# A two-layer transformer on one core: both head-size-8 attentions in one run of 32 rounds, and the feed-forwards in groups of four sequences

**Profile.** One profiled execution on the slowest core, in us unless ns is written; L12 is line 12 of the kernel. 1 busy time (PEld: TensorE's weight loads), 2 busy tenths in 40 slices (PEclk: granted clock), 3 DMA queues, 4 the chain that ended last, 5 costly groups with the idle time before them and its releaser, 6 DMA issues. The chain is left out here.

```text
span 3912.8 us, 102634 instructions
## 1 busy us (share of the span) xinstructions
PE 3701.5 (95%) x39043; PEld 3236.1 (83%) x39043; DVE 2320.6 (59%) x4208; ACT 2153.9 (55%) x5452; POOL 1215.1 (31%) x1313
## 2 busy tenths in 40 slices
PE   5999979999799799999999999699999999999899
PEld 3777757887699688988888898588888888888899
DVE  3777634665355466666666666555656565656454
ACT  3777635776344455555555555355555555554444
POOL 3222031221244233333333333223222222322443
PEclk7999956999699899999999999899999999999999
DMA  4333222332100100000000000000000000000000
GB/s 105 97 91 90 76 56 66 88 85 69 37 0 0 44 1 0 0 0 0 0 0 0 0 0 0 24 4 2 2 2 2 2 2 2 2 1 1 18 20 20
DMA packets 97879, 98.63 MB, mean 25 GB/s; under 512 B 27664, under 2 KB 73104, under 8 KB 97680
## 3 DMA queue, kind: packets, MB, share of 16 engines
q1 hardware_dynamic: 94480, 94.50, 8.9%
q10 hardware_dynamic: 3200, 1.31, 0.1%
HBM read 20.76 MB, written 5.24 MB: 7 GB/s over the span
## 5 line engine op out<-in xcount | busy, mean ns | idle before, releaser
L1089 POOL TENSOR_TENSOR a_probs<-a_probs,a_rsums 128x1024 f32<-128x1024 f32 x160 | 303.6, 1898 | 751.4 <-DVE a_rsums L1187 751.4
L1109 ACT ACTIVATE a_probs<-a_scores_banks,a_negmax 128x128 f32<-128x128 f32 x1280 | 366.5, 376 | 296.7 <-DVE a_negmax L1175 296.7
L1089 POOL TENSOR_TENSOR c_probs<-c_probs,c_rsums 128x616 f32<-128x616 f32 x160 | 201.4, 1259 | 768.5 <-DVE c_rsums L1187 768.4
L1109 ACT ACTIVATE c_probs<-c_scores_banks,c_negmax 128x77 f32<-128x77 f32 x1280 | 312.0, 334 | 203.8 <-DVE c_negmax L1175 203.8
L1168 DVE COPY c_outT<-c_out_bank 128x512 f32<-128x512 f32 x160 | 110.5, 691 | 371.0 <-PE c_out_bank L1329 310.5
L1452 ACT ACTIVATE f_gate<-f_up_bank,bias 128x256 f32<-128x256 f32 x320 | 151.1, 472 | 288.5 <-PE f_up_bank L323 287.5
L1476 DVE SCALAR_TENSOR_TENSOR f_hidden<-f_up_bank,bias,f_gate 128x256 f32<-128x256 f32 x320 | 149.6, 480 | 255.2 <-ACT f_gate L1452 137.1
L1168 DVE COPY a_outT<-a_out_bank 128x512 f32<-128x512 f32 x160 | 110.6, 691 | 298.3 <-PE a_out_bank L1329 246.3
L1175 DVE TENSOR_REDUCE a_negmax<-a_scores_banks 128x4 f32<-128x512 f32 x320 | 206.1, 685 | 73.2 <-PE a_scores_banks L1230 73.2
L741 DVE TENSOR_REDUCE a_negmax<-a_scores_banks 128x8 f32<-128x1024 f32 x160 | 195.4, 1222 | 76.1 <-PE a_scores_banks L798 74.4
L323 PE MATMUL f_up_bank<-f_high,w_high 128*128 128x256 f32 x640 | 214.7, 335 | 21.7 <-DVE f_hidden L1476 14.8
(11 more groups left out here) (344 smaller groups left out, 11562.3 us busy)
## 6 DMA issues: line engine op xcount, KB each, us to landing
a_q_stack<-a_q_compact SPq DMA_DIRECT2D x96, 160.0 KB, 3.5
a_k_stack<-a_k_compact SPq DMA_DIRECT2D x96, 160.0 KB, 3.6
c_q_stack<-c_q_compact SPq DMA_DIRECT2D x96, 160.0 KB, 3.2
c_k_stack<-c_k_compact SPq DMA_DIRECT2D x96, 96.2 KB, 2.7
x_tokens<-in_x SPq DMA_DIRECT2D x16, 320.0 KB, 4.9
a_out<-a_heads SPq DMA_DIRECT2D x64, 80.0 KB, 2.5
c_out<-c_heads SPq DMA_DIRECT2D x64, 80.0 KB, 2.1
out_x<-x_tokens SPq DMA_DIRECT2D x32, 160.0 KB, 1.9
```

Source lines behind the costliest of these rows:

```text
L1089: nc.gpsimd.tensor_tensor(probs[i][:], probs[i][:], rsums[(k - 1) % 2][:].unsqueeze(2).broadcast_to([P, UNIT, NK]), ALU.mult).then_inc(s_p ...
L1109: done = nc.scalar.activation(probs[i][:, h, :], scores[:, h // GROUP, h % GROUP * NK:(h % GROUP + 1) * NK], ACT.Exp, bias=negmax[k % 2][: ...
```

**Timings so far.**

| what | value |
|---|---|
| measured time, median of 3 | 3929.5 us (3903.45 to 3982.98) |
| the profiled execution: its own time, its span | 3914.55 us, 3912.8 us |
| mean granted TensorE clock | 0.951 |
| PE, DVE, ACT, POOL busy over the span | 95%, 59%, 55%, 31% |
| PE busy and granted clock, 200 to 300 us (self-attention) | 99.45 of 100 us, 1.00 |
| PE busy and granted clock, 480 to 500 us | 15.65 of 20 us, 0.50 |
| PE busy and granted clock, 500 to 520 us | 6.77 of 20 us, 0.50 |
| PE busy and granted clock, 520 to 540 us | 10.46 of 20 us, 0.59 |
| PE busy and granted clock, 620 to 640 us (cross-attention) | 20.00 of 20 us, 0.50 |
| PE busy and granted clock, 660 to 700 us | 39.87 of 40 us, 1.00 |
| PE busy and granted clock, 1000 to 1040 us | 20.84 of 40 us, 0.50 |
| feed-forward steps (products on VectorE) from 1100 to 1300 us | 119 |
| feed-forward steps in all | 320 in each feed-forward |

**Reference program.**

```python
def _ln(x, g, b):
    m = jnp.mean(x, axis=-1, keepdims=True)
    v = jnp.mean(jnp.square(x - m), axis=-1, keepdims=True)
    return (x - m) * jax.lax.rsqrt(v + EPS) * g + b

def _attn(x, ctx, wq, wk, wv, wo, bo, heads):
    b, n, _ = x.shape
    j = ctx.shape[1]
    dh = wq.shape[1] // heads
    scale = dh ** (-0.5)
    q = (x @ wq).reshape(b, n, heads, dh).transpose(0, 2, 1, 3)
    k = (ctx @ wk).reshape(b, j, heads, dh).transpose(0, 2, 1, 3)
    v = (ctx @ wv).reshape(b, j, heads, dh).transpose(0, 2, 1, 3)
    a = jax.nn.softmax(jnp.einsum('bhid,bhjd->bhij', q, k) * scale, axis=-1)
    out = jnp.einsum('bhij,bhjd->bhid', a, v).transpose(0, 2, 1, 3).reshape(b, n, heads * dh)
    return out @ wo + bo

# layer 0: x 64 x 128 x 160, context 64 x 77 x 96, 20 heads of size 8
h1 = _ln(x, n1_g, n1_b)
x = _attn(h1, h1, q1, k1, v1, o1_w, o1_b, heads) + x
h2 = _ln(x, n2_g, n2_b)
x = _attn(h2, context, q2, k2, v2, o2_w, o2_b, heads) + x
h3 = _ln(x, n3_g, n3_b)
a, g = jnp.split(h3 @ ff_w1 + ff_b1, 2, axis=-1)         # 2 x 640 wide
x = a * jax.nn.gelu(g, approximate=False) @ ff_w2 + ff_b2 + x
# layer 1: the same three parts with heads of size 64 and the tanh form of gelu
```

**Change tried.** The two small attentions become one stage of 32 rounds: rounds 0 to 15 are self-attention, rounds 16 to 31 cross-attention with the second set of weights, which is loaded and split during the first rounds. The statistics of a cross round wait for the residual sum of the same quad, 16 rounds before. Fillers of the cross rounds stay; the longer bursts of 12 go from five rounds to three. Rounds -1, 0 and 1 get four fillers at each place, and 60 stand in round -1 ahead of the transposition of the second norm. GpSimd in place of ScalarE issues the transfers of the row maxima, the second half of a norm's work on GpSimd and VectorE moves by a step or two, and on ScalarE the exponential goes ahead of the copy of the values. Both feed-forwards take quads in place of pairs: products of 128 by 512 into separate banks for gate and value, two output banks, and the second matrix one step later.

```diff
 
+    def stage(self, n):
+
+        return self.second if self.second and n >= self.second[0] else self.first
+
+    def wait_params(self, e, n):
+        start, params, weights = self.stage(n)
+        if isinstance(n, int) and n == start:
+            weights.wait_params(e)
+
     def vector_stats(self, e, n, seq):
         m = self.m
...
-                e.wait_ge(used, count)
         e.wait_ge(self.s_hT, 2 * n + part + 1)
-        nc.scalar.activation(self.y[:, part, :], self.bank[:], ACT.Identity,
-                             bias=self.params.norm_cols[:, 2 * part + 1:2 * part + 2],
-                             scale=self.params.norm_cols[:, 2 * part:2 * part + 1]).then_inc(self.s_y, 1)
+        cols = self.stage(n)[1].norm_cols
+        nc.scalar.activation(self.y[:, part, :], self.bank[:], ACT.Identity, bias=cols[:, 2 * part + 1:2 * part + 2],
+                             scale=cols[:, 2 * part:2 * part + 1]).then_inc(self.s_y, 1)
+
+    def scalar_high(self, e, n, par, part, parts_used):
+        nc = self.m.nc
+        used, count = parts_used
+        if part == 0 and due(count):
+            e.wait_ge(used, count)
         e.wait_ge(self.s_y, 2 * n + part + 1)
         nc.scalar.copy((self.yhigh if part else self.high[par])[:], self.y[:, part, :]).then_inc(self.s_high, 1)
...
-def attention_small(m, tag, cross, wo, context, params, weights, following):
+def attention_small(m, tag, wo, context, params, weights, following):
 
     nc = m.nc
     DH = 8
-    NK = CTX_TOK if cross else TOK
-    EVEN = NK + NK % 2
+    TOTAL = 2 * QUADS
+    LAST_UNIT = TOTAL * QUNITS
     HALF = D // 2
     SPREAD = 4
     ST_LAG, PV_LAG = 5, 6
     KEEP = {2: 3, 4: 3, 5: 4, 6: 3, 7: 4, 8: 6, 9: 4}
-    BURST, BURST_QUADS = 12, (1, 3, 6, 9, 12)
+    BURST, BURST_QUADS = 12, (18, 23, 28)
+    START, START_KEEP = 60, 4
...
-        wparts = [[sb(f"w{i}_{part}", [P, D], F32R) for part in ("high", "low", "stack")] for i in range(3)]
-        w_out = sb("w_out", [HALF, 2, D])
-        norm = QuadNorm(m, ctx, tag, even_bank, params, weights)
+        wparts = [[[sb(f"w{layer}{i}_{part}", [P, D], F32R) for part in ("high", "low", "stack")] for i in range(3)]
+                  for layer in range(2)]
+        w_out = [sb(f"w_out{layer}", [HALF, 2, D]) for layer in range(2)]
+        norm = QuadNorm(m, ctx, tag, even_bank, params[0], weights[0])
+        norm.second = (QUADS, params[1], weights[1])
...
-        s_shift_in = [sem(f"shift{i}_in") for i in range(2)]
+        s_shift_in = [m.ctx.enter_context(nc.semaphore(f"{tag}_shift{i}_in")) for i in range(2)]
...
+                ahead, nxt, prev = quad_of(k) + 2, quad_of(k) + 1, quad_of(k) - 1
+                if s == 0 and crossed(ahead) and live(ahead, TOTAL):
+                    if due(ahead - QUADS):
+                        sp.wait_ge(s_ctxT, ahead - QUADS)
+                    sp.dma_start(ctx_in[0:CTX_TOK, :, :], context(seq_of(ahead))).then_inc(s_ctx_in, 16)
+                if s == 6 and live(prev, TOTAL):
                     sp.wait_ge(s_heads, GROUPS * (prev + 1))
                     sp.dma_start(sums[:], heads[(local - 1) % 2][1:P:32, :, :]).then_inc(s_sums_in, 16)
...
+            def load_out(layer):
+                for j in range(GROUP):
+                    sp.dma_start(w_out[layer][(j % 2) * HALF // 2:(j % 2 + 1) * HALF // 2, j // 2, :],
+                                 wo[layer].rearrange("(g j d) n -> j d g n", g=GROUPS, j=GROUP)[j]).then_inc(s_wo_in[layer], 16)
+
             def prepare(k):
                 if k == QUNITS - 1:
-                    weights.wait_split(sp)
+                    weights[0].wait_split(sp)
+                    weights[1].sync_loads(sp, 0, weights[1].early)
+                    weights[1].sync_params(sp)
+                    load_out(1)
+                if k == 5 * QUNITS:
+                    weights[1].wait_split(sp)
                     following.sync_loads(sp, 0, following.early)
+                if k == (QUADS + 3) * QUNITS:
+                    sp.wait_ge(norm.s_y, 2 * QUADS)
+                    sp.wait_ge(norm.s_biased, QUADS)
                     following.sync_params(sp)
 
-            for j in range(GROUP):
-                sp.dma_start(w_out[(j % 2) * HALF // 2:(j % 2 + 1) * HALF // 2, j // 2, :],
-                             wo.rearrange("(g j d) n -> j d g n", g=GROUPS, j=GROUP)[j]).then_inc(s_wo_in, 16)
+            load_out(0)
             run(sp, step, prepare)
...
-            def step(q, k):
-                s, local, ahead = k % QUNITS, k // QUNITS, quad_of(q, k) + 2
-                seq = 8 * q + 4 * local + 8
-                if live(ahead, QUADS):
+            def step(k):
+                s, local, ahead = k % QUNITS, k // QUNITS, quad_of(k) + 2
+                seq = seq_of(ahead)
+                if live(ahead, TOTAL):
                     if s == 1:
                         norm.gpsimd_centre(pool, ahead, seq)
-                    if s == 2:
                         norm.gpsimd_h(pool, ahead)
-                if s == 7 and live(ahead, QUADS):
+                made = maxima_at(k)
+                if made:
+                    g, par, order, n = made
+                    pool.wait_ge(s_shift, order + 1)
+                    pool.dma_start(q_stack[par][31:P:32, g, :].bitcast(F32), shift[order % 2][:].bitcast(F32))\
+                        .then_inc(s_shift_in[order % 2], 16)
+                if s == 7 and live(ahead, TOTAL):
                     norm.gpsimd_bias(pool, ahead, seq)
 
...
+                    if n <= 1:
+                        act.wait_ge(s_ones, 6)
+                    if c == 0 and due(n - 1):
+                        act.wait_ge(s_pv, QUNITS * (n - 1))
+                    NK = keys_of(n)
+                    nc.scalar.copy(v[par][0:NK, 2 * c:2 * c + 2, :, 0:32:SPREAD],
+                                   (even_bank, odd_bank)[c][0:NK, 0:2 * D].rearrange("p (a h d) -> p a h d", a=2, h=HEADS)).then_inc(s_v, 1)
+                if s in (5, 7) and live(ahead, TOTAL):
+                    norm.scalar_affine(act, ahead, (s - 5) // 2)
+                if s in (6, 8) and live(ahead, TOTAL):
+                    norm.scalar_high(act, ahead, local % 2, (s - 6) // 2,
+                                     (s_proj, 4 * (ahead - 1)) if crossed(ahead - 2) else (s_vproj, 2 * (ahead - 1)))
+                made = maxima_at(k)
                 if made:
                     g, par, order, n = made
-                    act.wait_ge(s_maxT, 10 * q + order + 1)
-                    if not isinstance(q, int) or 10 * q + order >= 2:
-                        act.wait_ge(s_shift_in[order % 2], 16 * (5 * q + order // 2))
+                    act.wait_ge(s_maxT, order + 1)
+                    if order >= 2:
+                        act.wait_ge(s_shift_in[order % 2], 16 * (order // 2))
                     nc.scalar.copy(shift[order % 2][:], max_bank[0:GROUP * QUAD, 0:P]).then_inc(s_shift, 1)
-                    act.wait_ge(s_shift, 10 * q + order + 1)
-                    act.dma_start(q_stack[par][31:P:32, g, :].bitcast(F32), shift[order % 2][:].bitcast(F32))\
-                        .then_inc(s_shift_in[order % 2], 16)
-                n, kk = unit_of(q, k - PV_LAG), k - PV_LAG
-                if kk % 2 == 1 and live(n, UNITS):
...
             def prepare(k):
-                if k < len(weights.units):
-                    weights.scalar_high(act, k)
+                if k < len(weights[0].units):
+                    weights[0].scalar_high(act, k)
+                u = k - 4 * QUNITS
+                if u == 0:
+                    weights[0].wait_split(act)
+                if 0 <= u < len(weights[1].units):
+                    weights[1].scalar_high(act, u)
...
-                if s == 0 and live(ahead, QUADS):
+                if s == 0 and live(ahead, TOTAL):
+                    if crossed(ahead):
+                        dve.wait_ge(s_resid, 2 * (ahead - QUADS) + 2)
                     norm.vector_stats(dve, ahead, seq)
...
-                if s == 6 and live(ahead, QUADS):
+                if s == 7 and live(ahead, TOTAL):
                     norm.vector_low(dve, ahead, local % 2)
-                if s == 7 and live(ahead, QUADS):
+                if s == 9 and live(ahead, TOTAL):
                     norm.vector_stack(dve, ahead, local % 2)
...
                 extra = KEEP.get(s, 0) + (BURST if s == 1 and n in BURST_QUADS else 0)
-                count = extra if cross and 0 <= n < QUADS else 0
+                early = START if s == 4 and n == -1 else START_KEEP if n in (-1, 0, 1) else 0
+                count = extra if crossed(n) and n < TOTAL else early
+                query = wparts[1 if crossed(n) else 0][0][0]
 
                 def fill(place):
                     for i in range(count):
-                        nc.tensor.matmul(place[:, 0:D], wparts[0][0][:, 0:P], wparts[0][0][:], start=True, stop=True)
```

(211 more changed lines are left out.)

236 lines of the change are left out of this document (108 added, 128 removed).

**Predicted.** TensorE was taken to bound the kernel wherever the change acts, busy nearly throughout. The terms summed as 3929.5 - 112 + 5 - 44 = 3779 us, stated as 3775 us, with a range of 3715 to 3835 us.

**After the run.** The kernel now needs 3.2% less time.

| | before | after |
|---|---|---|
| measured time, median | 3929.5 us (3 runs), 3956.24 us with a fourth | 3791.21 us (4 runs, 3787.0 to 3797.55) |
| ratio | | 0.9682, 95% interval 0.9622 to 0.9741 |
| span of the profiled execution | 3912.8 us | 3795.8 us |
| mean granted TensorE clock | 0.951 | 0.970 |

What follows compares the result with a forecast made beforehand.

Steps and rivals of the forecast that it cites:

- The seam: Between self-attention and cross-attention: 68 us without a unit and 47 us of cold start go, 3 us given back; 112 us less.
- the empty stretch: Between the last maxima of the self-attention and the first of the cross-attention: 68 us without a unit, removed by one sequence.
- The cold term: Cross-attention before: 444.8 us for 159 units against 398 us at the warm pace; the cold start costs 47 us.
- the prediction's way to the other side: Cross rounds: with fewer bursts the clock falls to half and stays, adding 272 us, about 4050 us; slower by over 2% 0.03.
- The early fillers: Rounds 0 and 1: fillers warm the clock sooner, but these rounds also carry them; +5 us.
- The feed-forwards: Both feed-forwards: a quad step of 3.05 us, 0.31 us less in 80 steps of each; 50 us less 6 us, so 44 us.
- the second matrix: Feed-forward step: four records of this matrix take 0.43 us, counted twice for a quad beside eight products, 2.78 us together.
- entries and exits: Both feed-forwards: longer in groups of four, taking back 6 us of the 50 us saved.

**Why the prediction was right, and which of its terms were not.**

The prediction was 3775 us (3715 to 3835) and the change measured 3791.21 us, 0.968 of the time before (0.962 to 0.974). **The main cause is the seam between the two small attentions, which the change takes out: 102.4 us of the 117.0 us between the profiled spans.** With the two attentions merged and the feed-forwards left as they were, the kernel took 3814.3 us, 0.971 of the time before; so the seam makes most of the gain, and the feed-forwards a smaller part. The other edits to the attention (who issues the transfers of the maxima, the order of the norm's steps, fewer bursts) act in the steady rounds, and these hardly moved: 2.2 us less in rounds 4 to 14, 0.6 us more in rounds 20 to 29.

In part the closeness is luck. The terms add up to 151 us less, and the two profiles differ by 117 us. But the 3929.5 us that the forecast started from are 15 us above the profiled execution before (3914.55 us), and the profiled execution after (3797.55 us) is the slowest of its four, 6 us above their median.

**The seam: right, and its size nearly.** The prediction took 112 us: 68 us in which no unit starts, 47 us for a cold start of the cross-attention, 3 us given back. Measured are 65.4 us for the empty stretch (round 15 with what follows until the next round starts: 90.1 us before, 24.7 us after) and 37.0 us for the first four cross rounds (139.6 us before, 102.6 us after). The cold term was 10 us too large. Most of that, some 7 us, comes from comparing the mean of the whole stage with the pace of one warm stretch: five rounds of the stage also carry a burst of fillers (extra products that nothing reads) and take 1.4 us more at the full clock.

**Both halves came only with the merging.** 60 fillers at the entry of the cross-attention, in the kernel before, left the time at 0.9995 (0.9963 to 1.0026): the clock rose to 0.84 between 520 and 540 us and was at 0.50 from 540 to 560 us, and the first four cross rounds took 139.7 us as before. In the merged sequence TensorE comes to them at 1.00 (in one of five profiles, without the early fillers, it dipped for some 3 us at the seam, and round 16 took 27.0 us in place of 25.5 us).

**What keeps it there are the fillers, not the warm arrival.** This was the prediction's way to the other side: the clock falls to half in the cross rounds and stays there, for some 4050 us. It did not happen in the changed kernel, but it does without the fillers of the cross rounds: three rounds of 23.4 to 23.9 us at the full clock, then from round 19 on 39.5 us each at 0.50, and 3960.47 us in all, in one execution. With them the clock stood at 1.00 from 500 to 835 us in all four profiles of merged attentions. With 27 fillers a round takes 25.2 us. They cost 1.7 us of a round and are worth 14 us of it. The Trainium skill says in "TensorE: Matmul & The Clock Gate" (Part 1, The HAM clock gate) that throttled is the default state and that activity releases it. Here a busy engine alone did not release it: TensorE shows 100.00 us busy in the 100 us from 700 to 800 us of the kernel without those fillers, with the clock at 0.50 throughout.

Where the clock did come back in the cross rounds, a burst of 12 fillers had just run. In the kernel before these are the bursts of rounds 17 and 19 (timeline of PE, then TensorE by stretch: length, busy time and count, granted clock, DMA share, GB/s):

```profile
575.74 2.85 PE L783 MATMUL c_odd_bank<-c_w_high 128*128 128x160 f32 x12
...
653.52 2.85 PE L783 MATMUL c_odd_bank<-c_w_high 128*128 128x160 f32 x12
```

```profile
575.00:580.00 5.00, 5.00 (x32) 0.52 0.00 0
580.00:585.00 5.00, 4.93 (x107) 1.00 0.03 7
...
655.00:660.00 5.00, 5.00 (x51) 0.67 0.00 0
660.00:665.00 5.00, 5.00 (x96) 1.00 0.01 2
```

The first rise lasted 10 us, the second held until 965 us. Rounds 16 and 18, which have the smaller fillers but no burst, stayed at 0.50. The kernel without fillers lacks the bursts as well as the three to six fillers at other places; which of the two the changed kernel needs was not tried apart.

**The early fillers: right in sign.** The prediction counted +5 us for the fillers in and ahead of rounds 0 and 1, and the stretch to the start of round 4 grew by 7.3 us (179.1 us; 180.0 to 189.5 us in three other profiles with the same first rounds). With these fillers taken out it was 174.0 us, and round 0 took 30.6 us in place of 37.0 us, as in the kernel before. The time of the whole kernel cannot tell (3784.93 against 3791.21 us, with overlapping ranges). The 60 fillers do keep the clock up from 40 to 60 us (0.94 against 0.70), but by 60 us it is at 0.50 either way, and the fillers of round 0 then run at that clock. They fill time, and do not shorten it.

**The end of the sequence: a step that was missing.** From the start of the second-last round to the first step of the feed-forward the changed kernel's profile has 116.5 us, 14.6 us more than before. The clock fell at about 856 us, in round 30, where the kernel before held it into round 31. This is not in the program alone: the same attention code in front of the old feed-forwards kept 1.00 through round 30 and needed 94.6 us for this stretch, and without the early fillers it held into round 31, for 102.3 us. A further burst of 12 fillers in round 30 did not hold the clock: it fell some 18 us into that round, as it had without the burst, and the round took 31.0 us in place of 28.5 us. About 6 of the 14.6 us are another matter, the longer entry of the feed-forward below (23.8 us from the last residual sum to the first step, against 18.0 us).

**The feed-forwards: forecast 44 us less, 28 us measured, and for another reason.** The prediction set a step for four sequences at 3.05 us against 3.36 us for two steps of a pair. From first to last step the measure is 3.12 us (246.5 us in 79 steps of the first one) against 3.36 us, so 41.6 us are saved in both, not 50 us. The term that was off is the second matrix: its eight records take 0.98 us, where twice the 0.43 us of four was taken. And entries and exits grew by 14 us, not 6 us, as a norm of four sequences stands ahead of the first product: from the norm's first instruction to the first step it takes 19.6 us, against 14.4 us.

The wider products are the smaller part of the saving. Two pair steps that wait for nothing take 2 x 1.50 us in the trace before, a quad step 2.96 us; 0.04 us in 160 steps are 6 us. The Trainium skill ("TensorE: Matmul & The Clock Gate", Part 2, Back-to-back issue gap) puts the isolated distance of warm products at their columns by 2.4 GHz and 2.5 ns more, an estimate of 216 ns for 512 columns and 218 ns for two times 256. The trace agrees that the two cost about the same, 0.23 us against 2 x 0.12 us.

What goes is a wait of TensorE for VectorE, in a part of the kernel that the prediction had bounded by TensorE alone. Before, the records of the second matrix at 1203.57 us were followed by the next first product after 0.93 us, not 0.43 us, since that product waited for VectorE's:

```profile
1203.57 0.71 PE L1528 MATMUL f_y_bank<-w_out,f_hidden 128*128 128x160 f32 x4
1204.50 0.39 PE L323 MATMUL f_up_bank<-f_high,w_high 128*128 128x256 f32 x1 [0.23 <-DVE f_hidden L1476]
```

From 1060 to 1300 us, in which some 28 pairs pass, the products and the loads of weights waited so 28 and 27 times (total us, times, longest):

```profile
PE f_up_bank L323 <- DVE f_hidden L1476: 6.7, 28, 0.3
```

```profile
PEld f_up_bank L323 <- DVE f_hidden L1476: 12.9, 27, 0.5
```

From 980 to 1200 us of the changed kernel there is no such wait. One step of 2.0 us in place of 1.50 us in each of 64 pairs makes an estimate of 32 us, most of the 41.6 us. That the quad form removes the wait by giving VectorE a longer step to place its sums and statistics in was read from the two programs and not tried by itself.

**What to carry to other kernels.**

The stage boundary inside this pipelined kernel cost twice: its exit and entry (65 us), and the clock that fell in them (37 us more); fillers at the entry alone did not get the second part back. Fillers pay where steady rounds would otherwise lose the clock (1.7 us a round for 14 us), and cost where the clock is down with them as without them (round 0: 37.0 us against 30.6 us), so read granted clock and count of products by stretch, never busy share alone. When a change makes tiles larger, look first for the waits that it removes, and only then at the rate of the products.

**What was not expected of the hardware.**

Without fillers TensorE held the full clock for three cross rounds with 18.93 us of 20 us busy and 348 instructions, then fell to 0.50 and stayed there for over 500 us at 20.00 of 20 us busy with about 200 instructions: once down, the same rounds did not bring it up again. In the kernel before, from the same 0.50 and 20.00 of 20 us busy, the clock was up within 3 us of the end of a burst of 12 fillers, at about 580 and 658 us. And the same attention program fell at different places in different executions: at about 856 us (round 30) in one profile, between 880 and 900 us (round 31) in another; its rounds 0 to 2 took 91.0 us twice and 100.9 us twice. What decides between these stayed open.
